# A vision tower on eight cores: which engine splits which weight, and where, set by tables

## The chip, the cores and the metric

The kernel runs on the 8 cores of one Trainium2 chip. Each core computes one image of the batch, all run the same program, and nothing passes between them. The metric is the device time of the slowest core in microseconds; the median over several runs is compared.

## The reference, cut to what matters

```python
h = patches(x) @ W + b + pos            # 64 rows of 192, two class rows ahead: 66 x 192
h = h + complex_attention(layernorm(h))  # 12 heads of 16: softmax(sqrt((sr*sr + si*si) * scale)) @ v
x = layernorm(h)
for i in range(4):
    nx = t5_layer_norm(x, ln1[i])        # x * rsqrt(mean(x*x) + eps) * w
    x = x + softmax(q(nx) @ k(nx).T + bias) @ v(nx) @ attn_o[i]   # 12 heads of 64
    nx = t5_layer_norm(x, ln2[i])
    y = relu(nx @ ffn_wi[i]) @ ffn_wo[i]                          # 192 -> 768 -> 192
    if i in (1, 3):                      # eight experts, two chosen for each row, all computed
        y = y + sum(cw[:, e] * (gelu(nx @ w1[e]) @ w2[e]) for e in range(8))
    x = x + y
out = h + t5_layer_norm(x, ln_f)
```

## The kernel before, in words

Everything a core needs of the activations stays on chip: 66 rows of 192 columns. What moves is weights, 56 matrices of 576 KB, loaded by SyncE in the order of use (`WEIGHTS`, L77). Four of them (`attn_o`) are used as they come. The other 52 (`SPLITS`, L81, numbered m = 0 to 51) are multiplied in two parts, so that the fast matmul type keeps the precision of float32: ScalarE copies the raw weight, rounded, into `split[:, 0]` (the high part, `high_parts`, L761, the copy at L748), and VectorE or GpSimd subtracts that from the raw weight into `split[:, 1]` (the low part, `low_parts`, L266, the subtraction at L273). There are eight raw buffers and ten split buffers. A load into a raw buffer waits for the low part of the weight eight places earlier (L315), a high part for the last product with the weight ten places earlier (L768), TensorE for the low part of the weight it is about to use (L399).

The numbers by layer: layer 0 (dense) has 0 to 4 (q and k in two halves, v, then w1 and w2 of the dense block); layer 1 (experts) 5 to 7 and, for its dense and eight expert blocks, 8 to 25; layer 2 (dense) 26 to 30; layer 3 (experts) 31 to 51.

Who makes a low part is a rule before: VectorE the even m, GpSimd the odd ones (and 0 and 1 go to VectorE). Where in its program an engine makes them is written out by hand as "up to which m": ScalarE has up to three between the mean square and the scaled keys, one behind the context, one behind the second mean square, then two after each expert block. VectorE has some ahead of the residual that follows attention (L1028), one ahead of the gate, and, in a dense block, one behind its half of the activation (L1048) and one between the two low halves of the hidden rows (L1068). GpSimd makes its own behind the reciprocal root of the first norm of a layer, and behind the expert weights.

GpSimd also computes each norm's reciprocal root (`inverse_root`, L339, two instructions); ScalarE supplies the mean square (L776). Every engine works through its program in order, so a root waits for the low parts ahead of it.

A layer's attention: transposes of the rows (L462), products with q and k in two halves of the heads (`rows_main`, `rows_rest`), VectorE scales the queries (L1012) and ScalarE the keys (L824), TensorE transposes both (L471), ScalarE copies them (`qkT`), products, row maximum on VectorE, Exp on ScalarE (L829), transposes of the probabilities (L476), context, division by the sums through a diagonal matrix that VectorE makes (`inv_diag`, L1020), output products, residual on VectorE (L1031).

A dense block (layers 0 and 2): the first product is made half by half (`half_rows_in`, L437, six matmuls for each half); ScalarE applies Relu to the first half (L853), VectorE to the second (L1046); each half is transposed, its high part copied by ScalarE (L862), its low part made by VectorE (L1064), and multiplied with w2, with short filler matmuls (`warmth`) in between (`dense_rows_out`, L667). In an expert layer the first product is made for both halves together (`rows_in`), and the blocks are interleaved: transposes of block e, first product of block e+2, second product of block e-1. The gate's six small products stand behind the first block's (`route`, L718).

ScalarE's function tables are loaded by instructions that the compiler puts ahead of a function that needs another table: one at the first copy (L748), one at each change between Exp and Gelu.

## Time and profile before

| | |
|---|---|
| runs | 211.3, 211.49, 210.17 us; median 211.3 |
| profiled execution | 211.44 us, of which the slowest core's span 209.8 |
| spans of cores 0 to 7 | 200.4, 207.1, 201.5, 209.8, 205.6, 206.9, 204.8, 204.1 us |
| busy in the span | TensorE matmuls 90%, weight loads 59%, VectorE 58% (122.2 us), ScalarE 55% (115.7), GpSimd 46% (96.4) |
| chain that ended last | TensorE 58%, DMA 10%, issue 10%, ScalarE 8%, VectorE 6%, GpSimd 4% |

The profile is that of core 3, the slowest. TensorE's busy share counts the filler matmuls and pipelined matmuls overlap, so it is no measure of useful work. The chain is followed back from the last instruction, at each step to what released it. An idle time in brackets is that of the engine just ahead of the instruction, with what ended it. PEclk is the granted clock of TensorE in tenths of full speed, in 40 slices of 5.25 us.

### The profile page before, as it was taken

What the parts mean: (1) busy time and instruction counts of PE and PEld (TensorE: products, weight loads), DVE (VectorE), ACT (ScalarE), POOL (GpSimd) and SP (SyncE); (2) the same over time, 40 slices, a digit from 0 to 9 for tenths busy, and PEclk for the clock granted to TensorE, in tenths of its full rate; (3) what the DMA queues carried; (4) which work ended last, traced back from release to release, by engine and by line L of the source; (5) the groups of instructions that cost most, each with busy time, mean ns of one, the idle gap of its engine ahead of it and who ended that gap; (6) DMA issues with size and microseconds to landing.
All of it is one profiled execution on the core that took longest, in us unless ns stands there. A gap on an engine that the chain in (4) does not pass through costs nothing.

```text
span 209.8 us, 4679 instructions; the slowest of 8 cores (200.4 to 209.8 us)
## 1 busy us (share of the span) xinstructions
PE 189.4 (90%) x1500; PEld 123.6 (59%) x1500; DVE 122.2 (58%) x265; ACT 115.7 (55%) x191; POOL 96.4 (46%) x72
## 2 busy tenths in 40 slices
PE   6779978998899889999999888899889999999991
PEld 2322525475455656677788746564647656887890
DVE  0122676237664262689999852662724467999762
ACT  0052479746426554499866655824184649995300
POOL 5010303493104910159999984001088012999901
PEclk9975599699999987999999999959999999999997
DMA  5985999430482630248899992029309005670000
GB/s 116 273 282 94 283 312 338 148 116 0 157 313 96 196 145 0 61 178 261 276 319 321 340 397 116 0 58 383 105 21 322 19 12 214 191 262 3 0 3 13
DMA packets 9837, 35.38 MB, mean 169 GB/s; under 512 B 1957, under 2 KB 2195, under 8 KB 9813
## 3 DMA queue, kind: packets, MB, share of 16 engines
q1 hardware_dynamic: 9813, 35.07, 51.2%
q8 instruction: 13, 0.21, 0.4%
q14 instruction: 11, 0.09, 0.1%
HBM read 35.01 MB, written 0.06 MB: 167 GB/s over the span
## 4 chain that ended last, share of the span: by engine, by line
PE 58%; DMA 10%; issue 10%; ACT 8%; DVE 6%; POOL 4%; SPq 1%; POOLq 0%; DVEq 0%; ACTq 0%
PE big L394 40%; PE sc L394 11%; DMA raw<-weights 8%; PE tp L471 4%; ACT split L748 3%; POOL split L273 3%; DVE split L273 2%; DMA tokw<-weights 2%; ACT v_tok L751 1%; PE tp L476 1%; DVE hidT_lo L919 1%; POOL bias_split L369 1%; PE tp L394 1%; DVE shift L1016 1%; ACT k_tok L751 1%
## 5 line engine op out<-in xcount | busy, mean ns | idle before, releaser
L273 POOL TENSOR_TENSOR split<-raw,split 128x1152 fp32r<-128x1152 f32 x19 | 61.4, 3252 | 7.4 <-DVE cw L942 6.7
L748 ACT ACTIVATE split<-raw 128x1152 fp32r<-128x1152 f32 x40 | 44.9, 1160 | 4.3 <-DMA raw<-weights 4.1
L273 DVE TENSOR_TENSOR split<-raw,split 128x1152 fp32r<-128x1152 f32 x21 | 38.8, 1849 | 2.9 <-POOL rstd L341 1.0
L394 PE MATMUL big<-split,xT_hi 128*66 128x384 f32 (+1 forms) x192 | 36.5, 354 | 0.1
L340 POOL TENSOR_SCALAR rstd<-ms 66x1 f32<-66x1 f32 x9 | 1.9, 215 | 65.6 <-ACT sq L778 65.5
L394 PE MATMUL big<-split,hidT_hi 128*66 128x192 f32 x240 | 26.1, 257 | 0.3
L394 PEld LDWEIGHTS big<-split,hidT_hi 128*66 128x66 f32 x240 | 21.9, 137 | 5.3 <-issue 5.0
L394 PEld LDWEIGHTS big<-split,xT_hi 128*66 128x66 f32 (+1 forms) x192 | 16.3, 135 | 13.8 <-issue 11.7
L394 PE MATMUL big<-warm 128*128 128x512 bf16 x59 | 19.8, 460 | 4.2 <-POOL warm L343 1.7
L273 POOL TENSOR_TENSOR split<-wc_sb,split 128x1152 fp32r<-128x1152 f32 x6 | 20.5, 3411 | 6.6 <-DVE cw L942 6.6
L394 PE MATMUL big<-split,xT_lo 128*66 128x384 f32 (+1 forms) x96 | 21.8, 343 | 0.0
L394 PE MATMUL big<-split,hidT_lo 128*66 128x192 f32 x120 | 14.4, 253 | 1.0 <-DVE hidT_lo L919 1.0
L1012 DVE TENSOR_SCALAR q_tok<-big,rstd 66x384 f32<-66x384 f32 x8 | 4.9, 614 | 16.9 <-PE big L394 16.9
L751 ACT ACTIVATE xT_hi<-tp,feat_sb 128x66 fp32r<-128x66 f32 x8 | 2.5, 316 | 22.0 <-PE tp L464 17.5
L853 ACT ACTIVATE hid<-big,rstd 66x384 f32<-66x384 f32 x20 | 10.6, 574 | 5.4 <-PE big L394 5.4
L1057 DVE CAST hidT_hi<-tp 128x198 fp32r<-128x198 f32 x36 | 11.3, 353 | 3.3 <-PE tp L471 3.3
L919 DVE TENSOR_TENSOR hidT_lo<-tp,hidT_hi 128x198 fp32r<-128x198 f32 x40 | 12.6, 351 | 0.0
L394 PEld LDWEIGHTS big<-split,hidT_lo 128*66 128x66 f32 x120 | 11.6, 137 | 1.6 <-issue 1.6
L471 PE MATMUL tp<-ident,hid 66*128 66x66 f32 x120 | 11.6, 227 | 0.8 <-DVE hidT_lo L919 0.8
L394 PEld LDWEIGHTS big<-warm 128*128 128x128 bf16 x59 | 5.4, 111 | 11.6 <-issue 10.0
L394 PEld LDWEIGHTS big<-split,xT_lo 128*66 128x66 f32 (+1 forms) x96 | 9.5, 136 | 4.2 <-issue 2.0
L394 PE MATMUL sc<-split,xT_hi 128*66 128x384 f32 (+1 forms) x64 | 11.7, 352 | 0.0
(157 smaller groups left out, 294.6 us busy)
## 6 DMA issues: line engine op xcount, KB each, us to landing
raw<-weights SPq DMA_DIRECT2D x40, 576.0 KB, 6.2
tokw<-weights SPq DMA_DIRECT2D x6, 576.0 KB, 4.9
wc_sb<-weights SPq DMA_DIRECT2D x6, 576.0 KB, 6.0
o_raw<-weights SPq DMA_DIRECT2D x4, 576.0 KB, 8.3
wc_sb<-wcomplex SPq DMA_DIRECT2D x1, 768.0 KB, 7.4
tokw<-tok_w SPq DMA_DIRECT2D x2, 288.0 KB, 4.7
bias<-bias_rows SPq DMA_DIRECT2D x1, 204.2 KB
patch_sb<-patches SPq DMA_DIRECT2D x1, 198.0 KB, 2.8
```

Source lines behind the costliest of these rows:

```text
L273: engine.tensor_tensor(w[:, 1, :], raw[m % RAW_SLOTS][:, 0:SLOT], w[:, 0, :].bitcast(F32), ALU.subtract).then_inc(lo_ready[parity], 1)
L369: nc.gpsimd.tensor_tensor(bias_split[:, 1], bias[:, :], bias_split[:, 0].bitcast(F32), ALU.subtract).then_inc(bias_ready, 1)
L394: return nc.tensor.matmul(out_ap, lhsT, rhs, start=first, stop=last, **kw)
L471: last = nc.tensor.transpose(bank_ap[:, n * S:(n + 1) * S], src[:, j * 128:(j + 1) * 128], ident[0:S, 0:S])
L476: last = nc.tensor.transpose(tp[g][0:S, j * S:(j + 1) * S], prob[:, g, j, :], ident[0:S, 0:S])
L748: return nc.scalar.activation(dst, src, ACT.Copy)
L751: return nc.scalar.activation(dst, src, ACT.Identity, scale=scalar)
L853: nc.scalar.activation(hid[n % 2][:, b * HALF:(b + 1) * HALF], hid_banks(e)[b][0:S, 0:HALF], ACT.Gelu if e else ACT.Relu, scale=rstd[:, k: ...
L919: return nc.vector.tensor_tensor(dst, whole, hi.bitcast(F32), ALU.subtract)
L1012: nc.vector.tensor_scalar(tok["q"][:, half * HALF:(half + 1) * HALF], big[2 * half][0:S, 0:HALF], rstd[:, k:k + 1], None, ALU.mult).then_i ...
L1016: nc.vector.tensor_reduce(shift[:, half].rearrange("p (b j) -> p b j", b=2), scores(half)[0:S, :, 0:HP * S].rearrange("p b (j n) -> p b j ...
L1057: nc.vector.tensor_copy(hi[:, part_of[part], :], tiles(tp[part])).then_inc(hTd_ready, 1)
```

## The change

A table says which low parts GpSimd makes (3 to 13, 28 to 39, and the odd ones else), and tables by layer say up to which m each engine goes at each of its places. VectorE keeps the first three, and the even ones of the expert layers. GpSimd makes some behind the first root of a layer, waits there for VectorE's diagonal, makes more, and again behind the second root. ScalarE gets new places inside attention: behind the transposed queries and keys, and behind Exp. The dense block uses `rows_in`, both transposes stand together, the high products ahead of the low ones, and three filler matmuls stand where there were five in three places. Two tiny activations load the tables of Sqrt (at the start) and of Exp (behind the mean square of layer 2). The gate's products with the last 64 columns come first.

```diff
+LOW_BY_POOL = {m for m in range(len(SPLITS)) if 3 <= m < 14 or 27 < m < 40 or m % 2 and m > 14}
+
+POOL_LOWS = ((6, 8, 10), (13, 14, 14), (32, 34, 36), (39, 40, 40))
+DVE_LOWS = (3, 15, 28, 41)
+HIGHS = ((8, 9, 10, 12, 13, 14), (15, 16, 17, 18, 18), (32, 33, 34, 36, 37, 38), (39, 40, 41, 43, 43))
+LAST_LOWS, LAST_HIGHS = (29, len(SPLITS)), (32, len(SPLITS))
...
         def low_by(m):
-            return m % 2 if m > 1 else 0
+            return int(m in LOW_BY_POOL)
...
                     inverse_root(rstd[:, k:k + 1], ms[:, k:k + 1], EPS_RMS).then_inc(rstd_ready, 1)
-                    first = split_no("qk0", layer) + SPLIT_SLOTS
                     if which == 1:
-                        split_at = low_parts(nc.gpsimd, pool, 1, split_at, first - 1)
-                    elif layer in MOE_LAYERS:
-                        pool.wait_ge(cw_ready, MOE_LAYERS.index(layer) + 1)
-                        split_at = low_parts(nc.gpsimd, pool, 1, split_at, first + 1)
-                for e in range(1, blocks_of(layer)):
-                    split_at = low_parts(nc.gpsimd, pool, 1, split_at, ahead(layer, e))
+                        split_at = low_parts(nc.gpsimd, pool, 1, split_at, POOL_LOWS[layer][0])
+                        pool.wait_ge(diag_ready, 2 * (layer + 1))
+                        split_at = low_parts(nc.gpsimd, pool, 1, split_at, POOL_LOWS[layer][1])
+                    else:
+                        split_at = low_parts(nc.gpsimd, pool, 1, split_at, POOL_LOWS[layer][2])
+                if layer in MOE_LAYERS:
+                    i = MOE_LAYERS.index(layer)
+                    pool.wait_ge(cw_ready, i + 1)
+                    for e in range(blocks_of(layer)):
+                        split_at = low_parts(nc.gpsimd, pool, 1, split_at, min(ahead(layer, e), LAST_LOWS[i]))
...
                     hi, lo, bank_ap = hidT_hi[n % 2], hidT_lo[n % 2], big[2][0:S, 0:D]
-                    warmth(2, sc[0])
+                    warmth(3, sc[0])
                     pe.wait_ge(hid_a_ready, hid_a_count(layer, 0))
                     tiles_T(tp[0], hid[n % 2], firsts).then_inc(hT_full, 1)
-                    warmth(2, sc[0])
+                    pe.wait_ge(hid_d_ready, layer + 1)
+                    tiles_T(tp[1], hid[n % 2], seconds).then_inc(hT_full, 1)
                     parts = weight("w2", layer)
                     pe.wait_ge(hTa_ready, 2 * dense_before(layer) + 1)
                     rows_out_high(bank_ap, hi, parts, firsts)
-                    pe.wait_ge(hid_d_ready, layer + 1)
-                    tiles_T(tp[1], hid[n % 2], seconds).then_inc(hT_full, 1)
+                    pe.wait_ge(hTa_ready, 2 * dense_before(layer) + 2)
+                    rows_out_high(bank_ap, hi, parts, seconds)
                     pe.wait_ge(hTd_ready, before + 1)
                     rows_out_low(bank_ap, lo, parts, firsts)
-                    warmth(1, sc[0])
-                    pe.wait_ge(hTa_ready, 2 * dense_before(layer) + 2)
-                    rows_out_high(bank_ap, hi, parts, seconds)
...
-                    half_rows_in(k, banks[0], w1, 0, hid_full)
-                    half_rows_in(k, banks[1], w1, 1, hid_full)
+                    rows_in(k, hid_banks(0), weight("w1", layer), hid_full)
...
+            def table_of(function):
+                nc.scalar.activation(table_bait[:, 1:2], table_bait[:, 0:1], function)
...
+            act.wait_ge(consts_ready, 1)
+            table_of(ACT.Sqrt)
             x_main(0)
...
-            split_at = high_parts(split_at, 8)
+            split_at = high_parts(split_at, 7)
...
                 mean_square(k)
-                split_at = high_parts(split_at, first - 1)
+                if layer - 1 in MOE_LAYERS:
+                    table_of(ACT.Exp)
+                split_at = high_parts(split_at, HIGHS[layer][0])
...
                     copy(qkT[:, half].rearrange("p x j n -> p (x j n)"), tp[half][:, 0:KT * S]).then_inc(qT_ready, 1)
+                    split_at = high_parts(split_at, HIGHS[layer][1])
...
+                    split_at = high_parts(split_at, HIGHS[layer][2])
...
-                split_at = high_parts(split_at, first)
+                split_at = high_parts(split_at, HIGHS[layer][3])
...
-                split_at = high_parts(split_at, first + 1)
+                split_at = high_parts(split_at, HIGHS[layer][4])
...
-                    split_at = high_parts(split_at, ahead(layer, e))
+                    if layer not in MOE_LAYERS:
+                        split_at = high_parts(split_at, HIGHS[layer][5])
+                    elif e != blocks_of(layer) - 2:
+                        split_at = high_parts(split_at, min(ahead(layer, e), LAST_HIGHS[MOE_LAYERS.index(layer)]))
...
-                split_at = low_parts(nc.vector, dve, 0, split_at, first - 7)
...
-                split_at = low_parts(nc.vector, dve, 0, split_at, first - 3)
...
-                if layer in MOE_LAYERS:
-                    split_at = low_parts(nc.vector, dve, 0, split_at, first - 1)
+                split_at = low_parts(nc.vector, dve, 0, split_at, DVE_LOWS[layer])
...
-                        split_at = low_parts(nc.vector, dve, 0, split_at, first - 1)
...
-                        if part == 0 and layer not in MOE_LAYERS:
-                            split_at = low_parts(nc.vector, dve, 0, split_at, first + 1)
+                    if layer not in MOE_LAYERS:
+                        add_block(layer, e)
...
-                    if layer in MOE_LAYERS and e != blocks_of(layer) - 2:
-                        split_at = low_parts(nc.vector, dve, 0, split_at, ahead(layer, min(e, blocks_of(layer) - 2)))
+                    if layer in MOE_LAYERS and e < blocks_of(layer) - 2:
+                        split_at = low_parts(nc.vector, dve, 0, split_at, ahead(layer, e))
```

## Rows read from the trace of the kernel before

**Rows 1.** The page, granted clock of TensorE in 40 slices, in tenths.
```profile
PEclk9975599699999987999999999959999999999997
```
**Rows 2.** Timeline (start us, us, engine, line, operation), transposes behind the complex attention: core 0, core 3.
```profile
33.35 0.32 PE L464 MATMUL tp<-ident,h_pad 66*128 66x66 f32 x1
...
38.95 0.32 PE L464 MATMUL tp<-ident,h_pad 66*128 66x66 f32 x1
```
**Rows 3.** Timeline, start of the complex attention on ScalarE and TensorE.
```profile
12.80 1.28 ACT L748 ACT_TABLE_LOAD   x1 [12.80 <-PE tp L464]
...
14.57 5.93 PE L394 MATMUL big<-wc_sb,x0T 128*66 128x384 f32 x8 [0.65 <-ACT x0T L748]
```
**Rows 4.** Timeline, output products and residual of layer 0, TensorE and VectorE.
```profile
51.88 2.17 PE L394 MATMUL big<-o_raw,ctxT 128*66 128x192 f32 x12
...
53.70 1.35 DVE L273 TENSOR_TENSOR split<-tokw,split 128x1152 fp32r<-128x1152 f32 x1
54.96 0.48 DVE L1031 TENSOR_TENSOR h_pad<-big,h_pad 66x128 f32<-66x128 f32 x2
```
**Rows 5.** Timeline, dense block of layer 0: TensorE and one copy of ScalarE.
```profile
56.20 1.03 PE L394 MATMUL big<-split,xT_hi 128*66 128x384 f32 x4
...
59.85 0.35 PE L471 MATMUL tp<-ident,hid 66*128 66x66 f32 x3
...
61.78 0.34 ACT L748 ACTIVATE hidT_hi<-tp 128x198 fp32r<-128x198 f32 x1 [1.15 <-PE tp L471]
...
63.43 0.45 PE L394 MATMUL big<-split,hidT_lo 128*66 128x192 f32 x3 [0.32 <-DVE hidT_lo L919]
...
64.54 0.22 PE L464 MATMUL tp<-ident,h_pad 66*128 66x66 f32 x1
```
**Rows 6.** Timeline, first block of layer 1: first products, ScalarE's activation.
```profile
83.42 0.89 PE L394 MATMUL big<-split,xT_hi 128*66 128x384 f32 x4
...
85.43 0.58 ACT L853 ACTIVATE hid<-big,rstd 66x384 f32<-66x384 f32 x1 [0.75 <-PE big L394]
```
**Rows 7.** The page, groups of instructions: count, then busy us and mean ns.
```profile
L394 PE MATMUL big<-split,hidT_hi 128*66 128x192 f32 x240 | 26.1, 257 | 0.3
```
**Rows 8.** Waits (us in total, times, longest), and ScalarE's timeline in layer 1.
```profile
PE tp L471 <- ACT k_tok L751: 2.6, 3, 1.0
ACT prob L829 <- PE big L394: 3.6, 3, 1.2
...
65.42 3.26 ACT L748 ACTIVATE split<-raw 128x1152 fp32r<-128x1152 f32 x3
...
70.81 0.58 ACT L751 ACTIVATE k_tok<-big,rstd 66x384 f32<-66x384 f32 x1 [0.55 <-PE big L394]
```
**Rows 9.** The page, DMA issues: count, KB each, median us to landing.
```profile
raw<-weights SPq DMA_DIRECT2D x40, 576.0 KB, 6.2
```
**Rows 10.** Timeline, first Exp of layer 2 and the transposes behind it.
```profile
131.10 1.28 ACT L829 ACT_TABLE_LOAD   x1 [0.36 <-PE sc L394]
...
133.03 0.51 PE L476 MATMUL tp<-ident,prob 66*66 66x66 f32 x6 [0.32 <-ACT prob L829]
```
**Rows 11.** Timeline, end of layer 1's blocks and start of layer 2.
```profile
116.53 0.56 PE L471 MATMUL tp<-ident,hid 66*128 66x66 f32 x6 [0.76 <-DVE hidT_lo L919]
...
119.03 2.52 DVE L273 TENSOR_TENSOR split<-raw,split 128x1152 fp32r<-128x1152 f32 x1 [0.53 <-ACT split L748]
...
122.55 0.25 PE L464 MATMUL tp<-ident,h_pad 66*128 66x66 f32 x1 [0.76 <-DVE h_pad L954]
```
**Rows 12.** GpSimd's splits (duration ns min/median/max), last diagonal and second root of layer 0.
```profile
L273 POOL TENSOR_TENSOR split<-raw,split x19: 2631/3765/3872, 41.1 to 195.8; 128x1152 fp32r<-128x1152 f32 x19
...
50.24 0.57 DVE L1020 TENSOR_TENSOR inv_diag<-ident,rc 66x396 f32<-66x396 f32 x1
...
56.55 0.22 POOL L340 TENSOR_SCALAR rstd<-ms 66x1 f32<-66x1 f32 x1 [7.61 <-ACT sq L778]
56.91 0.56 POOL L341 TENSOR_TENSOR rstd<-rstd,exponent 66x1 f32<-66x1 f32 x1
```

More of the change, by code:

```diff
@@ L721, in route @@
                     pe.wait_ge(gate_lo_ready, 1)
-                    for n, (x, part) in enumerate(((xT_hi, 0), (xT_hi, 1), (xT_lo, 0))):
-                        mm(tp[1][0:S, 0:EXPERTS], x[:, 0, :], gate_split[:, part, i, 0, :], n == 0, False)
-                        last = mm(tp[1][0:S, 0:EXPERTS], x[0:TAIL, 1, :], gate_split[0:TAIL, part, i, 1, :], False, n == 2)
+                    products = ((xT_hi, 0), (xT_hi, 1), (xT_lo, 0))
+                    for n, (x, part) in enumerate(products):
+                        mm(tp[1][0:S, 0:EXPERTS], x[0:TAIL, 1, :], gate_split[0:TAIL, part, i, 1, :], n == 0, False)
+                    for n, (x, part) in enumerate(products):
+                        last = mm(tp[1][0:S, 0:EXPERTS], x[:, 0, :], gate_split[:, part, i, 0, :], False, n == 2)
                     last.then_inc(lg_full, 1)
                 if layer not in MOE_LAYERS:
-                    w1, banks = weight("w1", layer), hid_banks(0)
-                    half_rows_in(k, banks[0], w1, 0, hid_full)
-                    half_rows_in(k, banks[1], w1, 1, hid_full)
+                    rows_in(k, hid_banks(0), weight("w1", layer), hid_full)
                     dense_rows_out()
@@ L810, in _ @@
                 transposed_probs(0, g)
-            split_at = high_parts(split_at, 8)
+            split_at = high_parts(split_at, 7)
             for layer in range(LAYERS):
                 k = ln_no(layer, 1)
-                first = split_no("qk0", layer) + SPLIT_SLOTS
                 x_main(k)
                 mean_square(k)
-                split_at = high_parts(split_at, first - 1)
+                if layer - 1 in MOE_LAYERS:
+                    table_of(ACT.Exp)
+                split_at = high_parts(split_at, HIGHS[layer][0])
                 act.wait_ge(rstd_ready, k + 2)
@@ L1005, in _ @@
                 k = ln_no(layer, 1)
-                first = split_no("qk0", layer) + SPLIT_SLOTS
                 x_tail(k)
                 dve.wait_ge(rstd_ready, k + 2)
-                split_at = low_parts(nc.vector, dve, 0, split_at, first - 7)
                 for half in range(2):
```

18 lines of the change are left out of this document (4 added, 14 removed).

## The prediction

> **What bounds the kernel now.** The profiled execution took 211.44 us, of which the slowest core's span is 209.8; 1.6 us lie around it, and the median of the runs, 211.3, is 0.1 us from it, so a sum made on the span can be set against the median as it is. I read the page first: TensorE is busy for 90% of the span and stands for 58% of the chain that ended last; no other engine reaches 60%. So the question is where TensorE waits, where it does work that could be shorter, and at which clock it runs. The row of granted clock [rows 1] has four low places: slices 2 to 4, slice 7, slices 14 and 15, slice 26. The first is dear: the transposes behind the complex attention start at 38.95 on the slowest core and at 33.35 on core 0, which kept its clock there [rows 2], 5.6 us for (0.3+0.5+0.5) x 5.25 = 6.8 us of missing clock. That is 0.82 us for each us missing, or 0.41 for each us at half rate.
>
> Then I followed the chain in order of time and, wherever it left TensorE, opened that stretch engine by engine. In the two expert stretches it hardly leaves TensorE: these are bound by matmuls, and the change moves none of them. It leaves it in six kinds of place, and these are the first six terms below.
>
> **Part by part.**
>
> *Early Sqrt table load.* ScalarE's first table load, 1.28 us, starts only when the first transposes are there (12.80), and the first product of the complex attention waits for the copy behind it, with TensorE idle 0.65 us [rows 3]. The change gives ScalarE a dummy activation near the start, where it has nothing to do until 12.80; behind its wait for the constants stands only that same copy. The gain lies between the 0.65 of idle time and the 1.28 of the load (two filler matmuls run until shortly before the product): 0.8.
>
> *No VectorE splits ahead of the residual.* In the first layer the twelve output products end at 51.88 + 2.17 = 54.05, but VectorE is in its second split until 55.05 and adds the residual at 54.96 [rows 4]. Without the two splits it starts about 0.1 after the products: 0.8 (bounds 0.6 to 0.9). The third layer has the same two splits, but it stands in the low clock of slice 26 and its products end late; I count nothing there.
>
> *Dense blocks.* From the first product to the transposes of the next layer the block now takes 64.54 - 56.20 = 8.34 us; between the halves of the low parts VectorE has a split in its program, and the last three products, which wait 0.32 for the second half, start at 63.43 [rows 5]. The new first half is the one the expert layers use: products from 83.42, and the activation, 0.58 long, starts 2.01 later [rows 6]. So 2.59 to its end; 0.15 for each hand-over (an estimate from gaps of 0.1 to 0.2 in these rows); 0.35 for three transposes and 0.34 for the copy [rows 5]: 2.59 + 0.15 + 0.35 + 0.15 + 0.34 + 0.15 = 3.73 at the first product with w2. The second half's transposes and copy follow in the shadow of these products. Eighteen products at 26.1/240 = 0.109 us [rows 7] end at 5.69, and from the end of the last one to the next transposes it is 64.54 - (63.43 + 0.45) = 0.66 [rows 5]: 6.35 instead of 8.34. Gain 2.0 in each of two layers, 4.0 (bounds 3.4 and 4.6). The filler matmuls that go were in TensorE's waiting time; what late cover costs is the clock, a rival below.
>
> *Splits of ScalarE levelled.* In the second, third and fourth layers TensorE waits for ScalarE's scaled keys, 2.6 us in three waits, because three weight splits, 3.26 us, stand ahead of them on ScalarE [rows 8]. The tables leave one split there in two of these layers and, in the third, the Exp load. I count 2.6 (bounds 2.0 and 3.1). Against it: a split now stands between the transposed keys and the second half's keys, in a gap of 0.55 [rows 8]; a split takes 3.26/3 = 1.09, so the second keys come up to 0.54 late, and their transposes have products and q transposes queued ahead that cover about 0.3. I take 0.2 in each of four layers, -0.8 (bounds 0 and -2.2). The split behind the first Exp falls into a gap of 1.2 (three waits, 3.6 together) [rows 8] and costs nothing. Each of these splits also waits for its weight to land; a landing takes 6.2 us at the median [rows 9] and SyncE issues it when the low part eight places earlier is done, in order. In the new order of low parts nearly every such issue comes sooner than before, so I count no wait; one landing missed would cost up to those 6.2.
>
> *Early Exp load.* In the third layer the load (131.10, 1.28) stands at the first Exp; TensorE waits 0.32 for the probabilities [rows 10]. Moved behind the mean square it takes the place where three splits stood, and is over before the first keys are ready. 0.3 (bounds 0.3 and 1.3).
>
> The Trainium skill, "ScalarE: Activation LUTs", section "What ACT_TABLE_LOAD costs", puts a switch at about 2.66 us, the load plus a drain of 1.38. In every load of this trace ScalarE stood idle ahead of it, so no row shows a drain; the moved load is the first to stand right behind other work. With it the first keys would be some 0.6 us late, and the sum below 0.6 smaller.
>
> *End of the second layer's expert blocks.* TensorE stands 0.76 us ahead of the last block's transposes, waiting for VectorE's low part, and 0.76 ahead of the next layer's transposes, waiting for the residual behind a VectorE split of 2.52 us [rows 11]. The first goes because VectorE has one split fewer among its blocks, at least 1.35 [rows 4], and runs that much ahead; the second because that split is gone. 1.5 (bounds 0.8 and 1.9). The new gate order has the same six small products: 0, give or take 0.3.
>
> *More low parts on GpSimd.* They go from 25 to 36, VectorE's from 27 to 16 (three at the start, thirteen in the expert layers). One takes GpSimd 2.63 us at the least and 3.77 at the median, when VectorE splits too [rows 12]; VectorE's takes 1.35 in a dense layer and 2.52 at the end of the expert blocks [rows 4, 11]. GpSimd also makes the reciprocal roots, so each new split is queued ahead of one: this is the new wait. In the first layer it waits for the second inverse diagonal (50.24 + 0.57), then splits twice: 50.9 + 5.3 = 56.2. The root takes 0.92 (56.55 to 57.47, before that GpSimd idles 7.6) [rows 12]: ready at 57.1. The activation that needs it comes at 54.15 (residual) + 1.24 + 2.01 = 57.4. It fits by 0.3; the next two low parts end at 62.4, when the next layer's squares are due near 62.9 (55.4 + 6.35, and 1.1 behind its transposes). In attention VectorE has no split beside GpSimd any more, so I take 2.63 and count nothing.
>
> **Sum.** 0.8 + 0.8 + 4.0 + 2.6 - 0.8 + 0.3 + 1.5 = 9.2 us. Clock: slices 14, 15 and 26 miss (0.2+0.3+0.5) x 5.25 = 5.2 us, worth 5.2 x 0.82 = 4.3 [rows 1, 2]. Both lie in attention stretches where TensorE has just waited for keys or Exp, waits that go; but other cores fell elsewhere and the slowest of eight counts. I take half, 2.1. 211.4 - 9.2 - 2.1 = 200.1, said as 200. I leave slices 2 to 4 and 7 as they are: the first fell before the moved load could matter, and around the second nothing is changed.
>
> **Rivals.**
>
> *GpSimd late.* If the new splits take 3.77, the first layer's root comes at 50.9 + 7.5 + 0.9 = 59.3, 1.9 behind the activation; two more splits then end at 66.8, with the next root at 67.7, about 1.3 behind the next layer's scaled queries (due near 66.4: 55.4 + 1.9 + 6.35, and 2.8 behind the transposes). 3.2 in each dense layer, 6.4: 211.4 - 9.2 + 6.4 = 208.6. For it: the margin is 0.3 us, and the median in [rows 12] is the slow one. Against: the 3.77 were all beside VectorE's splits. 0.12.
>
> The Trainium skill, "GPSIMD Engine Reference", section "4.1 Engine selection", advises VectorE for elementwise work with two inputs, as GpSimd is about twice slower; 2.63 against 1.35 here agrees. It speaks against moving eleven splits, 14 us of engine time more; what that costs is only what reaches a root, as above.
>
> *The clock falls in the dense blocks: slower.* The change removes two filler matmuls per dense block and the interleaving that kept TensorE fed, and leaves it waiting at the transposes and again at the copies. If the clock falls there and stays low through the attention that follows, 6.4 + 16 = 22 us run at half rate in each of two places: 45 x 0.41 = 18, and 211.4 - 9.2 + 18 = 220. It decides from 9.2/0.41 = 22 us of added half-rate time. For it: the clock did fall in stretches with small work. Against: it is full in slices 10 to 12, the dense block of the first layer [rows 1], and the new block is shorter and denser. 0.05.
>
> *Nothing much.* If the freed places are filled by the next wait (the keys by the queries' rows, the residual by the transposes' fillers) and the split in the gap costs its full 0.55 four times, only the dense blocks' lower bound remains beside it: 3.4 - 2.2 = 1.2, 210.2. 0.05.
>
> *More than I count.* The low clock of slices 14, 15 and 26 goes and the upper bounds hold: 1.3 + 0.9 + 4.6 + 3.1 + 1.3 + 1.9 = 13.1, and 4.3 of clock: 194. 0.08.
>
> The forecast has the remaining 0.70. That the change does not do what it says I hold for small: the tables can be counted out, and the one open thing, an extra table load, would cost 1.3 and stays in the range.
>
> **Numbers.** The forecast's own lower bounds, 0.65 + 0.6 + 3.4 + 2.0 - 2.2 + 0.3 + 0.8 = 5.6 with no clock given back, end at 205.8; 195.5 leaves out half of "more than I count". Range 195.5 to 205.5. About 1% is what a measurement of this kernel can tell from no change. Faster by over 1% (below 209.2): the forecast, the rival above it and the late GpSimd, which lies at its edge, 0.90; within 1%: 0.05; slower: 0.05.
>
> **What would show it.** Right: no table load at 12.80 or at the third layer's Exp; from the dense block's first product to the next layer's transposes about 6.4 us; no wait of TensorE for scaled keys over 0.4; the residual right behind its products in every layer; GpSimd busy near 125 us (96.4 + 11 x 2.63), VectorE near 105 (122.2 less eleven of 1.35 to 2.52). Wrong: activations of dense blocks or scaled queries waiting for the root on GpSimd; new low digits of granted clock in the dense blocks; ScalarE waiting for a landing in attention; second keys late by half a microsecond or more.

## The result and the profile after

The changed kernel takes 196.0 us (median of 4 runs, 193.16 to 197.35) against 211.27 (210.17 to 211.49) before. The ratio, taken from undisturbed runs alone, is 0.9204 with a 95% interval of 0.9018 to 0.9391, which is 194.4 us: faster, as forecast, but by more than the range of 195.5 to 205.5 allowed; the median of all four lies just inside it. The profiled execution took 194.7 us with a span of 193.1 on core 6; I had summed to 200.1.

The page of the kernel after, busy time by engine, granted clock and the chain's shares:

```profile
PE 179.0 (93%) x1496; PEld 119.7 (62%) x1496; DVE 106.5 (55%) x254; ACT 116.6 (60%) x193; POOL 121.8 (63%) x84
...
PEclk9975589799999999999999999999999999999999
...
PE 84%; ACT 3%; issue 3%; DVE 3%; DMA 3%; POOL 1%; SPq 0%; POOLq 0%; DVEq 0%; ACTq 0%
```

GpSimd and VectorE are where the counting put them (near 125 and 105), and TensorE's share of the chain rose from 58 to 84%. In the row of clock, the low places behind the first are gone on this core, but for a short one right after it, against [rows 1].

To separate the work from the clock, I took the time from the transposes that open one block to those that open the next, on core 0, which kept its clock in nearly all of both executions:

| stage (core 0) | before | after | gained | forecast |
|---|---|---|---|---|
| first transposes to layer 0 | 21.02 | 20.78 | 0.2 | 0.8 |
| layer 0, attention | 16.65 | 15.84 | 0.8 | 0.6 |
| layer 0, dense block | 9.15 | 6.94 | 2.2 | 2.0 |
| layer 1, attention | 16.38 | 15.59 | 0.8 | 0.7 |
| layer 1, expert blocks | 39.91 | 37.50 | 2.4 | 1.5 |
| layer 2, attention | 17.67 | 15.83 | 1.8 | 1.0 |
| layer 2, dense block | 9.15 | 6.94 | 2.2 | 2.0 |
| layer 3, attention | 16.56 | 15.63 | 0.9 | 0.7 |
| layer 3, expert blocks and end | 41.6 | 41.0 | 0.6 | 0 |

Core 0's span went from 200.4 to 188.1: 12.3 where I had 9.2. The slowest core stood 9.4 above the fastest before (209.8 and 200.4) and 5.3 after (193.1 and 187.8): 4.1 of clock given back where I had 2.1. These two make up 5.1 of the missing 5.4; the other 0.3 is that another core is now the fastest.

Where the clock came back shows when the same stages are read on the slowest cores, 3 before and 6 after. From the first transposes to layer 0 they take 26.48 and 25.62, so the long fall in slices 2 to 4 is there in both. Layer 1's attention takes 18.08 and 15.59, layer 2's 19.94 and 15.83: against core 0, core 3 had lost 1.7 and 2.3 there, core 6 nothing. These two make up 4.0 of the 4.1.

Timeline of the start of the complex attention, core 0 after (start us, us, engine, line, operation, idle time and releaser), beside [rows 3]:

```profile
12.39 0.25 PE L465 MATMUL tp<-ident,x_pad 66*128 66x66 f32 x1
12.47 0.23 ACT L745 ACTIVATE x0T<-tp 128x66 f32<-128x66 f32 x1 [8.16 <-PE tp L463]
...
13.12 0.83 PE L407 MATMUL big<-wc_sb,x0T 128*66 128x384 f32 x2
```

The table load is gone from between transposes and copy; the first product stands 1.0 behind the first transposes (12.13), where it stood about 2.1 behind.

Timeline of layer 0 from its output products to the next transposes, core 0 after, beside [rows 4, 5, 12]:

```profile
46.04 2.17 PE L407 MATMUL big<-o_raw,ctxT 128*66 128x192 f32 x12
...
48.32 0.48 DVE L1037 TENSOR_TENSOR h_pad<-big,h_pad 66x128 f32<-66x128 f32 x2 [1.64 <-PE big L407]
...
49.56 0.89 PE L407 MATMUL big<-split,xT_hi 128*66 128x384 f32 x4
...
50.41 0.22 POOL L349 TENSOR_SCALAR rstd<-ms 66x1 f32<-66x1 f32 x1
50.77 0.56 POOL L350 TENSOR_TENSOR rstd<-rstd,exponent 66x1 f32<-66x1 f32 x1
...
51.56 0.58 ACT L859 ACTIVATE hid<-big,rstd 66x384 f32<-66x384 f32 x1 [0.75 <-PE big L407]
...
53.23 1.27 PE L407 MATMUL big<-split,hidT_hi 128*66 128x192 f32 x12 [0.39 <-ACT hidT_hi L745]
...
55.69 0.22 PE L463 MATMUL tp<-ident,h_pad 66*128 66x66 f32 x1
```

The residual starts 0.1 behind the products; the block takes 55.69 - 49.56 = 6.13 (forecast 6.35); GpSimd comes to the root without idling, and the root is out at 51.33, 0.2 ahead of the activation that needs it (forecast 0.3).

Timeline of layer 1's keys on ScalarE and TensorE, core 0 after, beside [rows 8]:

```profile
56.56 1.15 ACT L745 ACTIVATE split<-tokw 128x1152 fp32r<-128x1152 f32 x1
58.50 0.58 ACT L748 ACTIVATE k_tok<-big,rstd 66x384 f32<-66x384 f32 x1 [0.78 <-PE big L407]
...
60.29 1.16 ACT L745 ACTIVATE split<-wc_sb 128x1152 fp32r<-128x1152 f32 x1
61.35 0.56 ACT L748 ACTIVATE k_tok<-big,rstd 66x384 f32<-66x384 f32 x1
...
61.69 0.37 PE L470 MATMUL tp<-ident,q_tok 66*128 66x66 f32 x3
62.06 0.37 PE L470 MATMUL tp<-ident,k_tok 66*128 66x66 f32 x3
```

ScalarE now waits for the products (0.78), not TensorE for the keys. The split in the gap does make the second keys late: their transposes stand 0.37 behind the queries', 0.21 in the first half (59.24, 59.45), so about 0.16.

Timeline of layer 2's moved Exp load, core 0 after, beside [rows 10]:

```profile
109.56 0.19 ACT L779 ACTIVATION_READ_ACCUMULATOR sq<-h_pad 66x1 f32 x1
109.77 1.28 ACT L771 ACT_TABLE_LOAD   x1
...
111.83 0.58 ACT L748 ACTIVATE k_tok<-big,rstd 66x384 f32<-66x384 f32 x1 [0.57 <-PE big L407]
```

The load starts 0.02 behind the end of the work before it, and the keys still find ScalarE idle for 0.57.

Timeline of the end of layer 1, core 0 after, beside [rows 11]:

```profile
103.70 0.53 PE L470 MATMUL tp<-ident,hid 66*128 66x66 f32 x6
...
107.80 0.61 DVE L963 SCALAR_TENSOR_TENSOR h_pad<-big,cw,h_pad 66x128 f32<-66x128 f32 x2 [1.23 <-PE big L407]
...
108.78 0.22 PE L463 MATMUL tp<-ident,h_pad 66*128 66x66 f32 x1
```

Both waits of 0.76 are gone. Last, what I had at nothing: the gate's six products in the timeline of core 0 before, with the residual wait of layer 2,

```profile
78.17 0.67 PE L394 MATMUL tp<-gate_split,xT_hi 128*66 128x8 f32 x4
78.78 0.37 PE L394 MATMUL tp<-gate_split,xT_lo 128*66 128x8 f32 x2
79.08 0.92 PE L394 MATMUL sc<-split,xT_hi 128*66 128x384 f32 x4
...
133.11 0.25 PE L464 MATMUL tp<-ident,h_pad 66*128 66x66 f32 x1 [0.70 <-DVE h_pad L1031]
```

and the gate after:

```profile
73.84 0.23 PE L407 MATMUL tp<-gate_split,xT_hi 64*66 64x8 f32 x2
...
74.06 0.28 PE L407 MATMUL tp<-gate_split,xT_hi 128*66 128x8 f32 x2
...
74.25 0.89 PE L407 MATMUL sc<-split,xT_hi 128*66 128x384 f32 x4
```

0.91 from the first gate product to the next block's before, 0.41 after.

### The profile page after: what moved, and what is told of

It is laid out like the page before. It is cut to its first block, busy times and chain, and to the rows that moved or that the text cites. A ratio compares the mean times of both kernels' runs of the same rounds, so it can differ in the third digit from the quotient of the medians.

```text
span 193.1 us, 4671 instructions; the slowest of 8 cores (187.8 to 193.1 us)
## 1 busy us (share of the span) xinstructions
PE 179.0 (93%) x1496; PEld 119.7 (62%) x1496; DVE 106.5 (55%) x254; ACT 116.6 (60%) x193; POOL 121.8 (63%) x84
## 4 chain that ended last, share of the span: by engine, by line
PE 84%; ACT 3%; issue 3%; DVE 3%; DMA 3%; POOL 1%; SPq 0%; POOLq 0%; DVEq 0%; ACTq 0%
PE big L407 58%; PE sc L407 16%; PE tp L470 8%; DMA tokw<-tok_w 3%; ACT v_tok L748 1%; DVE shift L1023 1%; PE tp L475 1%; POOL bias_split L379 1%; PE tp L465 1%; PE tp L463 1%; ACT csq L800 0%; ACT probT L745 0%; PE tp L407 0%; ACT hidT_hi L745 0%; DVE mag L990 0%
## 5 line engine op out<-in xcount | busy, mean ns | idle before, releaser
L282 POOL TENSOR_TENSOR split<-raw,split 128x1152 fp32r<-128x1152 f32 x27 | 81.1, 3025 | 10.5 <-DVE cw L951 6.1
L407 PE MATMUL big<-split,xT_hi 128*66 128x384 f32 (+1 forms) x192 | 35.4, 355 | 0.1
L282 DVE TENSOR_TENSOR split<-raw,split 128x1152 fp32r<-128x1152 f32 x13 | 26.3, 2030 | 2.2 <-POOL rstd L350 1.0
L407 PE MATMUL big<-split,hidT_hi 128*66 128x192 f32 x240 | 25.5, 256 | 0.8 <-ACT hidT_hi L745 0.8
L407 PEld LDWEIGHTS big<-split,xT_hi 128*66 128x66 f32 (+1 forms) x192 | 16.2, 136 | 13.0 <-issue 10.7
L282 POOL TENSOR_TENSOR split<-wc_sb,split 128x1152 fp32r<-128x1152 f32 x6 | 18.2, 3033 | 8.4 <-DVE cw L951 6.3
L407 PE MATMUL big<-warm 128*128 128x512 bf16 x59 | 19.3, 445 | 4.0 <-POOL warm L352 1.7
L407 PE MATMUL big<-split,xT_lo 128*66 128x384 f32 (+1 forms) x96 | 20.8, 340 | 0.0
L407 PEld LDWEIGHTS big<-split,hidT_lo 128*66 128x66 f32 x120 | 11.7, 137 | 0.0
L407 PE MATMUL sc<-split,xT_hi 128*66 128x384 f32 (+1 forms) x64 | 11.6, 352 | 0.0
L470 PEld LDWEIGHTS tp<-ident,hid 66*128 66x128 f32 x120 | 9.6, 142 | 2.4 <-issue 2.3
```

Source lines behind the costliest of these rows:

```text
L282: engine.tensor_tensor(w[:, 1, :], raw[m % RAW_SLOTS][:, 0:SLOT], w[:, 0, :].bitcast(F32), ALU.subtract).then_inc(lo_ready[parity], 1)
L407: return nc.tensor.matmul(out_ap, lhsT, rhs, start=first, stop=last, **kw)
L470: last = nc.tensor.transpose(bank_ap[:, n * S:(n + 1) * S], src[:, j * 128:(j + 1) * 128], ident[0:S, 0:S])
```

## The experiments

Each is given with the median of its runs and, where it decides, the spans of its cores; the kernel before was timed beside each group, at 210.1 to 211.2. "Long low" counts cores of the profiled execution that were at half rate for over 10 us from some 12 us on, in the complex attention.

**e1: the early Sqrt load alone, on the kernel before.**

```diff
+ table_of(ACT.Sqrt)
  x_main(0)
```

> The kernel before with the early Sqrt load alone. Theory A (the early load also brings TensorE's clock back sooner in the complex attention): the first product of the complex attention 1.0 to 1.1 us after the first transposes instead of 2.1; at most two of the eight cores keep the low clock there for over 10 us, where four did; the slowest core is 4 to 6 us faster, 205 to 207 us. Rival B (the low clock there is chance and the load is worth its own microsecond): the product comes 1.1 sooner as well, three to five cores keep the low clock for over 10 us, 210 to 210.5 us.

207.89 us (206.21 to 211.12), ratio 0.9858 (0.9763 to 0.9953): unclear. Long low on 2 cores, not 4; fastest core 201.0 to 202.7 in its runs, so no gain on a core that kept its clock. That points to the clock, and my sentence that the first fall came before the moved load could matter is in doubt; but the median doesn't show it, as e3 will tell, and the count of cores has to.

**e2: the kernel after without that load.**

```diff
- table_of(ACT.Sqrt)
  x_main(0)
```

> The changed kernel without the early Sqrt load. Theory A: the first product comes 2.1 us behind the first transposes, several cores have the low clock for over 10 us from there, 198 to 201 us. Rival B: only the product's microsecond is lost, 195 to 197 us, and the clock of the complex attention is as with the load.

196.18 us; fastest core 188.1 to 188.8, 0.6 to 1 above the kernel after (187.5 to 187.8). Long low on 4 cores. The median didn't move, as in the kernel after the slowest core is still one with a fall: for the time alone, inconclusive.

**e3: the new gate order alone, on the kernel before.**

```diff
- for x, part: mm(x[:, 0]); mm(x[0:TAIL, 1])
+ for x, part: mm(x[0:TAIL, 1])
+ for x, part: mm(x[:, 0])
```

> The kernel before with the new order of the gate's six products alone. Theory (it was a term that I left at nothing): the six products take 0.41 us instead of 0.90, in two layers, 1.0 us off the span of every core. Rival (the time between is filled by the wait for the activation behind it): the six are shorter, but the transposes behind the second block's products start no sooner, 0 to 0.3 us.

207.02 us; layer 1's expert stage 39.33 to 39.40 on all cores, from 39.91: about 0.55 in each of two layers. The median lies 3.9 below the 210.91 of the kernel before beside it, though the order explains 1.1 and five cores were long low: the slowest of eight cores moves a median of four by more than such an edit does.

**e4: the kernel after with the dense blocks in halves again.**

```diff
- rows_in(k, hid_banks(0), weight("w1", layer), hid_full)
+ half_rows_in(k, banks[0], w1, 0, hid_full)
+ half_rows_in(k, banks[1], w1, 1, hid_full)
```

> The changed kernel with the dense blocks as before (products half by half, transposes apart, five fillers), splits still by the tables. Theory (most of the dense blocks' gain is the joint first product and the joint halves, the splits that left VectorE are little of it): from the first product to the next layer's transposes 7.8 to 8.3 us instead of 6.13, the span 3.4 to 4.4 longer. Rival (VectorE's splits between the low halves were the cost): 6.4 to 7.0, the span 0.6 to 1.8 longer.

197.84 us, ratio 0.9376 (0.9283 to 0.9469); the two dense stages 8.5 and 8.8 against 6.94 after and 9.15 before. So taking the pairing away costs 1.6 and 1.9; the rest of the 2.2 fits the tables, which take VectorE's split out from between the halves (e6: 8.5 in both).

**e5: the kernel after without the early Exp load.**

```diff
- if layer - 1 in MOE_LAYERS:
-     table_of(ACT.Exp)
```

> The kernel after without the dummy activation that loads the Exp table in the third layer; all else as in the kernel after. By my prediction's step the load returns to the first Exp there, TensorE waits for the probabilities again by 0.3 us up to the length of the load, 1.3: the third layer's attention, 15.83 us between the transposes that start it and those of its dense block on core 0 of the kernel after, becomes 16.1 to 17.1, every other stage stays within 0.1, and the median rises from 196.0 to 196.3 to 197.3. Rival: the 1.84 us that this attention lost between the two kernels came from the three splits taken out of it alone, and the load is hidden wherever it stands: 15.8 and 196.0.

196.25 us; fastest core 188.2 to 190.4. The median hardly differs from the 196.0 of the kernel after. But in the profiled execution, at 198.04 the longest of the four, layer 2's attention took 18.3 to 19.7 on all cores, not 15.83. Timeline of it on TensorE, core 0:

```profile
117.81 0.51 PE L475 MATMUL tp<-ident,prob 66*66 66x66 f32 x6 [0.32 <-ACT prob L832]
...
119.25 0.51 PE L475 MATMUL tp<-ident,prob 66*66 66x66 f32 x6 [0.27 <-ACT prob L832]
...
122.94 4.10 PE L407 MATMUL big<-o_raw,ctxT 128*66 128x192 f32 x12
```

The first wait, 0.32, is what I read in [rows 10]; the second, 0.27, is not in the kernel before and comes with the split that the change puts behind the first Exp. All eight cores then fell to the lower clock there (from 119.9 to 128.1 us on, for 3.4 or 6.8 us), and the output products take 4.10 in place of 2.17.

**e6: the tables of splits alone** (dense blocks in halves, old gate order, no early loads).

```diff
+ POOL_LOWS, DVE_LOWS, HIGHS, LAST_LOWS, LAST_HIGHS
- table_of(ACT.Sqrt), table_of(ACT.Exp)
- rows_in (dense), gate by row tile
```

> The kernel before with the new tables of splits alone: dense blocks in halves, the old gate order and no early table loads. By the terms of my prediction the tables alone are worth 0.8 (residual), 2.6 - 0.8 (keys), 1.5 (end of the second layer's expert blocks) and about 0.8 of the dense blocks (no VectorE split between their halves), 4.9: fastest core 195.5 and median about 206. By the runs so far: fastest core 188 of the kernel after, plus 3.4 for two dense blocks, 1.1 for the gate order, 0.8 for the Sqrt load and 2.5 to 3.9 for the Exp load, which without the splits is a wait of 1.3 with the clock falling behind it: fastest core 195.5 to 197 and median 201 to 205. The wait in the third layer tells them apart: 0.3 at the probabilities by the prediction, 1.3 and low clock from about 125 us on most cores by the runs.

204.24 us; fastest core 192.6 in two runs, better than either account; the median lies in the range of the second. Long low on 7 cores. Layer 2's attention is 16.6 on the four cores that kept their clock there (15.83 with the load moved, so the load costs 0.8) and 19.4 to 19.5 on the four that didn't.

**e7: the root made late,** one split more ahead of it on GpSimd.

```diff
- POOL_LOWS = ((6, 8, 10), (13, 14, 14), (32, 34, 36), (39, 40, 40))
+ POOL_LOWS = ((6, 9, 10), (13, 14, 14), (32, 35, 36), (39, 40, 40))
```

> The kernel after with one more low part, three in place of two, ahead of the reciprocal root of each dense block on GpSimd (and one fewer behind the next). In the kernel after GpSimd comes to that root at 50.41 without idling, the root takes 0.92 and the activation that needs it starts at 51.56, 0.75 behind ScalarE's earlier work. If that place is as full as my prediction had it (it fits by 0.3), one split of 2.63 makes the activation about 2.3 us late: the dense blocks, 6.94 us between transposes, take 9.0 to 9.4 in both layers, some microseconds of it may fall at the lower clock behind such a wait, and the median is 200 to 203. Rival: the residual and the products hide most of a late root, as the activation has more room than I worked out: the dense blocks stay under 7.6 and the median under 197.3.

202.43 us, ratio 0.9705 (0.9545 to 0.9865); dense stages 10.4 to 11.7. Timeline of layer 0's, core 0:

```profile
53.09 0.22 POOL L349 TENSOR_SCALAR rstd<-ms 66x1 f32<-66x1 f32 x1
...
54.17 0.58 ACT L859 ACTIVATE hid<-big,rstd 66x384 f32<-66x384 f32 x1 [3.28 <-POOL rstd L350]
...
54.89 0.89 PE L470 MATMUL tp<-ident,hid 66*128 66x66 f32 x6 [2.57 <-ACT hid L859]
56.03 2.16 PE L407 MATMUL big<-split,hidT_hi 128*66 128x192 f32 x12 [0.25 <-ACT hidT_hi L745]
```

The place is full: one split of 2.63 comes through as a wait of 2.57. The clock then falls on every core (twelve products 2.16, not 1.27), and the block loses 3.5 to 4.7 in all, more than I had expected.

**e8: four filler matmuls in the wait for the bias columns, on the kernel after.**

```diff
+ warmth(4, big[0])
  pe.wait_ge(bias_cols_ready, 1)
```

> The kernel after with four more filler matmuls of TensorE ahead of its wait for the bias columns (10.79, 1.24 us idle on core 0 of the kernel after), so that TensorE stands idle there by under 0.2. Theory: whether a core falls to the lower clock in the complex attention is decided by the idle time just ahead of it; the sooner first product took most of the long low stretches away (four cores of eight in the profile before, one in the profile after), and filling the last wait takes the rest: no core is low for over 5 us between 11 and 26 us, the spread between the fastest and the slowest core's span falls from 5.3 to 2 to 4 us, and the median is 193 to 195. Rival: that idle time has no part in it (the small products of the complex attention, or chance, decide): one to four cores low for over 10 us there as before, and 195.5 to 197.

192.89 us (191.17 to 193.33), against 193.16 to 198.35 in eight runs of the kernel after (the result's four and e11's), and ratio 0.9203 (0.9039 to 0.9368) against the kernel before of its own group; no core low, long or short, at the start. The wait in the kernel after and here (timelines of core 6 and core 0):

```profile
10.71 1.24 PE L407 MATMUL big<-warm 128*128 128x512 bf16 x5 [1.24 <-DVE bias_cols L912]
```

```profile
9.43 1.04 PE L407 MATMUL big<-warm 128*128 128x512 bf16 x4
10.73 1.24 PE L407 MATMUL big<-warm 128*128 128x512 bf16 x5 [0.27 <-DVE bias_cols L913]
```

**e9: two fewer splits ahead of the first layer's scaled input, on the kernel after.**

```diff
- split_at = high_parts(split_at, 7)
+ split_at = high_parts(split_at, 5)
- HIGHS = ((8, 9, 10, 12, 13, 14), ...
+ HIGHS = ((6, 8, 10, 12, 13, 14), ...
```

> The kernel after with two fewer weight splits of ScalarE ahead of the first layer's scaled input (up to the fifth instead of the seventh; the two are made up in gaps of the first layer's attention). Theory: on a core whose complex attention ran fast these splits wait for their weights to land (1.10, 1.04 and 0.98 us on core 4 of the kernel after), the scaled input is queued behind them and TensorE waits 2.43 for it, with the clock low from 34.4 to 41.2; the landings set a floor that a faster prologue can't pass. Then such a core's wait at the first layer's first product falls below 0.5 us, its first layer's attention (transposes to transposes) falls from 18 or more to 16.5 or less, cores with a slow prologue don't change, and the median falls by 0.3 to 1.5, to 194.5 to 195.7. Rival: the landings only come one place later, as the next splits wait for them ahead of the scaled keys: TensorE waits as long, at the keys, and the median is 195.7 to 196.5.

196.22 us, and neither theory: the wait for landings went, but layer 0's attention rose to 18.5 to 19.9 on the cores with a fast start. My own edit had put a split behind the second Exp (TensorE, core 0):

```profile
44.82 0.57 PE L407 MATMUL sc<-probT,v_tok 66*64 66x66 f32 x12 [1.30 <-ACT v_tok L748]
...
47.19 4.10 PE L407 MATMUL big<-o_raw,ctxT 128*66 128x192 f32 x12
```

A new wait of 1.30, and again a fall behind it.

**e10: e8 and e9 together, with the two splits in better gaps.**

```diff
+ warmth(4, big[0])
- HIGHS = ((8, 9, 10, 12, 13, 14), (15, 16, 17, 18, 18), ...
+ HIGHS = ((6, 8, 9, 11, 12, 13), (14, 16, 17, 18, 18), ...
```

> The kernel after with both the four filler matmuls ahead of the bias columns and two fewer splits ahead of the first layer's scaled input, this time with the two made up in gaps that nothing stands behind (behind each half's scaled keys in the first two layers), none behind the second Exp. Theory: the earlier try lost because its split behind the second Exp made TensorE wait 1.30 for the values and the clock fell there (the output products took 4.10 in place of 2.17 on core 0); without it the landings cost nothing: no core waits over 0.3 for its scaled input in the first layer (1.24, 0.66, 0.56 and 0.35 on four cores with the filler alone), the first layer's attention takes 15.7 to 16.2 on all cores, and the median is 0.3 to 1.0 below the filler alone, 192 to 192.6. Rival: the landings come late wherever the splits stand, and the wait moves to the scaled keys: 192.9 or more, attention of the first layer 16.5 or more on some cores.

191.91 us (191.74 to 192.33). No core waits over 0.3 for its scaled input; layer 0's attention is 15.7 to 16.2 on seven cores. One core fell there, one in layer 2.

**e11: the kernel after again,** unchanged.

> The kernel after, unchanged, beside the other kernels of this call on the same chip, to tell the spread of its prologue. Theory: whether a core falls to the lower clock for long in the complex attention differs from execution to execution (1, 3, 0 and 2 cores of 8 in the profiles of the kernel after and of three kernels that share its prologue): 0 to 4 cores, median 194.5 to 197, fastest core 187.5 to 188.5. Rival: it is a property of the kernel or the chip, and the number of such cores is 1 again.

196.17 us (193.85 to 198.35); long low on 2 cores.

**e12: the filler alone, on the kernel before.**

```diff
+ warmth(4, big[0])
  pe.wait_ge(bias_cols_ready, 1)
```

> The kernel before with the four filler matmuls ahead of the bias columns alone; the Sqrt load stays where it was, and TensorE still waits 0.65 for the copy behind it. Theory: what decides the clock in the complex attention is the idle time of TensorE just ahead of it, both waits together, so that either taken away helps: cores low for over 10 us there fall from four of eight to 0 to 2, and the median from 210 to 211 to 206 to 208.5, while the fastest core stays at 200 to 201. Rival: the wait for the copy behind the table load is enough by itself: three or more cores low for over 10 us, median 209.5 or more.

207.45 us (207.08 to 208.05), against 207.49 to 211.66 for the kernel before of its group; long low on no core; fastest core 200.6 to 201.0.

**e13: e10 with a filler matmul ahead of the two waits left in each attention.**

```diff
+ warmth(1, tp[1])
  lower(1)
...
+ warmth(1, sc[0])
  context(0)
```

> The kernel with filler and two fewer splits ahead, and one filler matmul more in front of each of the two waits that TensorE has left in the second half of every attention (0.34 for the shift, 0.34 for the values). Theory: a fall of the clock there follows TensorE's waits, the step by which I gave back half of the mid-layer clock; with the two waits down to about 0.15 no core falls for over 5 us between 40 and 160 us (one core of eight did, from 119.9 to 126.7), the attention of clean cores stays at 15.6 to 15.85, and the median falls from 191.9 to 189.5 to 191. Rival: these falls come by chance at the small matmuls themselves, whatever the waits: one or two cores of eight fall again and the median is 191.5 to 192.5. Second rival: the fillers delay the products behind them, 0.1 to 0.4 in each attention on every core, with fastest cores at 187.5 to 188.5 in place of 187.0.

189.85 us (189.57 to 190.23), ratio 0.9013 (0.8967 to 0.9059): faster than both kernels. No core falls between 40 and 160 us, and the spans lie within 186.7 to 188.7. In its other three executions no core is above 188.4, where each of e10's four has one or two at 190.2 to 190.7. The values' products in layer 2 in e10 (core 4, which fell) and in e13 (core 0):

```profile
119.11 0.57 PE L407 MATMUL sc<-probT,v_tok 66*64 66x66 f32 x12 [0.34 <-ACT v_tok L749]
...
121.49 3.79 PE L407 MATMUL big<-o_raw,ctxT 128*66 128x192 f32 x11
```

```profile
119.23 0.38 PE L407 MATMUL sc<-warm 128*128 128x512 bf16 x1
119.74 0.57 PE L407 MATMUL sc<-probT,v_tok 66*64 66x66 f32 x12
```

**e14: the kernel after without the early Sqrt load, with the filler.**

```diff
- table_of(ACT.Sqrt)
+ warmth(4, big[0])
  pe.wait_ge(bias_cols_ready, 1)
```

> The kernel after without the early Sqrt load, but with the four filler matmuls ahead of the bias columns: which of the two idle times of TensorE ahead of the complex attention counts. Theory: both together count, and either taken away helps: 0 to 2 cores of eight low for over 10 us in the complex attention (four without either), median 193 to 195.5, and all cores about 0.9 us later than with the load moved as well. Rival: the wait for the copy behind the table load is enough by itself in this kernel: three or more cores low, median 196 or more.

194.73 us, ratio 0.925 (0.9161 to 0.9338); long low on no core. The stage from the first transposes to layer 0 is 20.7 to 21.5, some 0.9 longer than with the load moved (19.6 to 20.8 in e8). So both idle times count, and the filler does most: it is enough without the moved load.

Long low in the complex attention, all profiles together: with neither early load nor filler (before, e2, e3, e6) 20 of 32 cores; with the load alone (after, e1, e4, e5, e7, e9, e11) 11 of 56; with the filler (e8, e10, e12, e13, e14) none of 40.

The traces say more on which cores fall. A core's clock first rises to full at 4.4 to 7.7 us, at another time on each core and in each execution. Of the 88 cores without the filler, 49 had risen before 6.0 us, and 46 of these fell between 11 and 14 us; of the 39 that rose later, 2 did. Without the early load all 20 of these falls lasted 13.7 us or more; with it 17 of 28 lasted 3.4. With the filler no core fell there, though 14 of the 40 had risen before 6.0. By these counts the early load shortens the fall and the filler prevents it.

## Why the prediction was wrong

The direction held, and so did most of the mechanisms; but the sum of 200.1 lies 5.4 us above the profiled execution, and two of its steps failed. The terms of the work came to 9.2, where core 0 shows 12.3. And I gave back half of the clock of the later slices, 2.1, where the profiled pair shows 4.1.

*The clock, the half.* That later falls follow waits, for which I took half, is supported from both sides: added waits bring falls (e5, e7, e9), and filling the last ones takes the rest away (e13). Core 3 before had lost 1.7 and 2.3 to such falls, and core 6 after has none of them. In part that is luck. Cores still fell in attention after the change, as I had feared (core 3 at 67.6, core 4 at 34.4, for 6.8 us each), but none of them was the core with the long fall at the start; in e11, the same kernel, one was, at 196.0. If the work is worth 12.3 in each of the four executions, 193.16 to 197.35 leave 5.8 to 1.6 for the clock, so in the longer ones my half was about right, and the terms of the work alone were too small.

The waits for keys and Exp that the change removes had a possible fall in their price. e5 says how much: the load at the first Exp is a wait of 0.3 with 0.3 behind it, costs 0.8 on a core that keeps its clock (e6), and 2.5 to 3.9 on one that doesn't. My term of 0.3 for the early Exp load counted the first wait alone, and its upper bound of 1.3 left the fall out.

*The clock at the start.* I wrote that I leave slices 2 to 4 as they are, since "the first fell before the moved load could matter". On the slowest core of the profiled pair they did stay, so this is no part of the 5.4. But the reason did not hold. The fall does start earlier (11.6 to 12.7 on four cores before, the load at 12.66 to 12.80), yet how long it lasts hangs on the moved load, and whether it comes on TensorE's wait of 1.24 for the bias columns, by the counts above. I had tied this fall to one instant and not asked which waits surround it. The medians below 208 of e1 and e12 show less than they seem to, as e3 came to 207.02 with neither.

*Terms of the work.* Gate order, 0 give or take 0.3: measured 0.55 in each of two expert layers (e3); I had no row for six small products in another order and bounded them too tightly. This is the largest of the misses in the work. Layer 2's attention: 1.0 forecast, 1.8 measured; 0.5 of the difference is the Exp load (0.8, not 0.3), and the rest fits the residual, for which the transposes on core 0 waited 0.70 there (the row of 133.11 above); I counted nothing because I looked at the slowest core, whose clock was low in that place. End of layer 1's blocks 1.5: measured 2.4 for the stage, 0.55 of it the gate; the rest, 1.9, is at my upper bound (e6, with the old gate order, has the same 1.9). Dense blocks 2.0: measured 2.2 each. Residual, keys and second keys: 0.8 and 0.9 per attention where I had 0.6 and 0.7; the split in the gap cost 0.16 where I had 0.2.

*Early Sqrt load, 0.8.* The first product comes 1.1 sooner. On core 0, with a short fall near 30 us in both kernels, the stage gained 0.2 only (20.78 against 21.02). Between e14 and e8, which differ by this load, cores without a fall in the stage take 20.68 in e14 and 19.56 to 19.96 in e8, and e2's fastest cores are 0.6 to 1 longer, so the term was about right there. In e1 the fastest cores gained nothing: on core 6 ScalarE then waits 2.30 for a weight to land, and layer 0's attention takes 18.61.

*Rivals.* "GpSimd late" was near: the root fits by 0.2, and one split more would have cost 3.5 to 4.7 per dense layer (e7), where I had 3.2. The Trainium skill, "GPSIMD Engine Reference", section "4.1 Engine selection", advises VectorE for elementwise work like these splits. In this kernel the slower engine costs something only once it makes a root late; up to there it is free. "The clock falls in the dense blocks" did not come: no wait in them is over 0.4, and e7 shows that a wait of 2.6 brings it. "More than I count", 194, is near what happened, and in the main for the reasons given there: the clock of the later slices came back and several terms lay near their upper bounds, with the gate order, which that rival left out. I gave it 0.08 and let the range leave half of it out. The terms did not miss on both sides: nearly all missed on the same one, and that was not in my range.

*Sum as measured, on core 0 and the spread:* 211.4 - 12.3 - 4.1 = 195.0, against 194.7 profiled, the rest being that the fastest core is no longer core 0 (187.8).

What stays open: why a core with the same waits falls in one execution and not in the next. At the start nearly all that fell had an early rise; why that matters, and what decides the falls in the layers, is not shown. Open, too, are the short falls of 3.4 us near 30 us, which e13 still shows on four cores.

## What to carry to other kernels

Price a wait of the matmul engine with the clock that may fall behind it: here a stall of 0.3 to 1.3 us cost 2.5 to 4 where the clock fell behind it, and the slowest of eight cores is one that fell. Count the cores that fall, and don't go by a median of four: in e3 it moved by 3.9 with an edit worth 1.1. When idle time on that engine can't be removed, filling it with idle matmuls into a free bank is worth trying before reordering anything else: twelve such matmuls and two moved splits took 6 us off the 196. And read each stage on a core that kept its clock as well as on the slowest one, since the slow core hides the waits that come next.

## What the hardware showed unexpectedly

*Landings behind a fast start.* On some cores whose complex attention keeps its clock, ScalarE's splits run into weights that have not landed; the scaled input of layer 0 is queued behind them. Timelines of ScalarE and TensorE, core 4 after:

```profile
33.85 1.16 ACT L745 ACTIVATE split<-tokw 128x1152 fp32r<-128x1152 f32 x1 [0.98 <-DMA tokw<-weights]
...
35.36 1.52 PE L407 MATMUL big<-split,xT_hi 128*66 128x384 f32 x4 [2.43 <-ACT xT_hi L748]
```

Its attention then took 20.46, with the clock low from 34.4 to 41.2. I had counted no wait for a landing. Core 4 was not the slowest, so this is no part of the 5.4.

*No drain at a table load.* The Trainium skill, "ScalarE: Activation LUTs", section "What ACT_TABLE_LOAD costs", adds a drain of 1.38 to the load. Behind busy work the load started after 0.02 and took 1.28, and the keys due 0.6 late by that rule came with 0.57 to spare; here the measurement decides.

*Small products grouped by rows.* Six products of 8 columns took 0.91 when 128-row and 64-row ones alternate and 0.41 with the 64-row ones together; the trace doesn't show why.
